# Latent attention and FP4 feed-forward of the last batches: an output product moved, SiLU on ScalarE, one link less

**Trace summary.** One profiled execution on the slowest core, in us unless ns is written; L12 is line 12 of the kernel. 1 busy time (PEld: TensorE's weight loads), 2 busy tenths in 40 slices (PEclk: granted clock), 3 DMA queues, 4 the chain that ended last, 5 costly groups with the idle time before them and its releaser, 6 DMA issues.

```text
span 776.4 us, 18451 instructions; the slowest of 8 cores (771.9 to 776.4 us)
## 1 busy us (share of the span) xinstructions
PE 709.0 (91%) x5797; PEld 598.5 (77%) x5797; DVE 483.2 (62%) x1381; ACT 384.9 (50%) x985; POOL 132.7 (17%) x218
## 2 busy tenths in 40 slices
PE   6999899989999899999999997897999999999854
PEld 5777899877788799998888886685777777777632
DVE  2898567698888776764343434672545656755763
ACT  2677433265665522224434334355777777766620
POOL 2211242200000122111000004551002111201110
PEclk8999999999999999999999999799999999999895
DMA  8950000000000030000000000000000000000000
GB/s 156 321 193 2 2 1 2 2 1 2 1 1 2 2 110 1 3 1 2 2 1 1 2 1 2 1 1 2 2 1 2 2 1 8 2 1 8 1 8 7
DMA packets 4373, 16.72 MB, mean 22 GB/s; under 512 B 684, under 2 KB 3309, under 8 KB 3514
## 3 DMA queue, kind: packets, MB, share of 16 engines
q1 hardware_dynamic: 4138, 15.48, 7.0%
q10 hardware_dynamic: 144, 0.08, 0.1%
HBM read 15.03 MB, written 0.52 MB: 20 GB/s over the span
## 4 chain that ended last, share of the span: by engine, by line
PE 68%; DVE 12%; issue 11%; ACT 4%; POOL 3%; DVEq 1%; DMA 0%; POOLq 0%; ACTq 0%
PE banks L1130 8%; PE banks L297 6%; PE banks L1142 4%; PE banks L805 4%; PE banks L237 4%; PE banks L848 4%; PE banks L219 3%; PE banks L226 3%; PE banks L223 2%; PE banks L275 2%; POOL r_ex L1019 2%; PE banks L825 2%; PE banks L255 2%; PE banks L320 2%; PE banks L798 2%
## 5 line engine op out<-in xcount | busy, mean ns | idle before, releaser
L1130 PE MATMUL banks<-part_xn_t,w 128*128 128x128 f32 x768 | 101.5, 275 | 0.0
L1130 PEld LDWEIGHTS banks<-part_xn_t,w 128*128 128x128 f32 x768 | 93.4, 192 | 0.2 <-issue 0.2
L64 POOL TENSOR_SCALAR rstd<-moments 128x1 f32<-128x1 f32 x64 | 12.2, 190 | 460.3 <-DVE moments L58 460.0
L1142 PE MATMUL banks<-w,part_h 128*128 128x128 f32 x512 | 74.7, 279 | 0.0
L297 PE MATMUL banks<-constants,part_probs 128*77 128x128 f32 (+1 forms) x512 | 73.4, 279 | 0.2 <-issue 0.2
L297 PEld LDWEIGHTS banks<-constants,part_probs 128*77 128x77 f32 (+1 forms) x512 | 60.9, 149 | 9.6 <-issue 8.0
L1142 PEld LDWEIGHTS banks<-w,part_h 128*128 128x128 f32 x512 | 64.8, 192 | 0.8
L1019 POOL TENSOR_TENSOR r_ex<-constants,r_shifted 128x8 f32<-128x8 f32 (+1 forms) x24 | 50.8, 2116 | 71.8 <-DVE r_shifted L1015 71.8
L656 DVE TENSOR_REDUCE part_peak<-banks 128x4 f32<-128x820 f32 (+1 forms) x48 | 44.8, 933 | 26.4 <-PE banks L275 22.3
L1274 DVE SCALAR_TENSOR_TENSOR x_all<-banks,part_gates,x_all 128x128 f32<-128x128 f32 x128 | 44.3, 346 | 21.2 <-PE banks L1142 16.1
L485 ACT ACTIVATE part_probs<-banks,part_minus_peak 128x205 f32<-128x205 f32 x128 | 53.3, 432 | 2.4 <-DVE part_minus_peak L665 2.4
(11 more groups left out here) (243 smaller groups left out, 1561.1 us busy)
## 6 DMA issues: line engine op xcount, KB each, us to landing
w<-in_w SPq DMA_DIRECT2D x1, 3076.0 KB, 23.5
w<-in_w SPq DMA_DIRECT2D x1, 2064.0 KB, 16.4
w<-in_w SPq DMA_DIRECT2D x1, 2060.0 KB, 15.2
w<-in_w SPq DMA_DIRECT2D x1, 2049.5 KB, 29.1
w<-in_w SPq DMA_DIRECT2D x1, 2049.0 KB, 11.2
w<-in_w SPq DMA_DIRECT2D x1, 1160.0 KB, 31.3
x_all<-in_x SPq DMA_DIRECT2D x4, 128.0 KB, 11.3
out_x<-x_all SPq DMA_DIRECT2D x4, 128.0 KB, 1.7
```

The lines of the kernel that those rows point to most:

```text
L1130: last = nc.tensor.matmul(up(n)[:, j * 128:(j + 1) * 128], w_in[:, col:col + 128], xn_t[b % 2][:, :], start=True, stop=True)
L1142: last = nc.tensor.matmul(down[m % 2][:, i * 128:(i + 1) * 128], h[m % 4][:, (2 * i + c) * 128:(2 * i + c + 1) * 128], w_out[:, (u * PER + ...
```

**Timings so far.**

- Median time: 778.33 us
- Profiled execution, its own time: 778.0 us
- Span of its slowest core (core 2): 776.4 us
- Spans of the eight cores: 771.9 to 776.4 us
- Busy: TensorE / VectorE / ScalarE / GpSimd: 709.0 / 483.2 / 384.9 / 132.7 us
- Mean granted TensorE clock of core 2: 0.968

**Computes.**

```python
# layer 3 attention: keys and values are the context and the latents (x) together
q = (lat @ Wq); k = (kv_input @ Wk); v = (kv_input @ Wv)
alphas = softmax(q * SCALE @ k.T)                 # 16 heads of 64
x = x + (alphas @ v) @ Wo
...
def fp4_quant_dequant(x):                         # blocks of 16 along the last axis
    scale = maximum(max(abs(xb)) / 6.0, 1e-12)
    xn = xb / scale
    return _GRID[searchsorted(_MID, abs(xn))] * sign(xn) * scale
# layer 3 feed-forward: width 128, hidden width 352; weights are quantised too
gate = fp4_linear(x, w_gate); y = fp4_linear(x, w_up)
x = x + fp4_linear(silu(gate) * y, w_down)
```

**Change tried.** The output product of batch 6 goes from step 32 to the end of step 30, and its addition to x with it. For batches 5, 6 and 7 ScalarE computes SiLU itself, where it computed a tanh of which a VectorE instruction then made the SiLU; that instruction is gone there. A one-element SiLU stands in step 32 behind ScalarE's second gap. The quantiser loses a link: the factor 1 - 2^-24 is applied in the product that makes the ratio, in every batch, for x and for h, and in the weights. Batches 5 and 6 have other PSUM banks, and batch 5 no longer waits for batch 4's end. Links of batches 4 to 7 stand in other gaps; in a gap VectorE takes later batches first.

```diff
+    LAST_BUT_ONE = (2, 3)
...
@@ -187,8 +188,10 @@
     def in_slot(b, g, s, run):
 
         for i in turns.present[b]:
-            if AT[i] == (g, s):
+            if AT[i] == (g, s) and not (layer == 3 and b == NB):
                 run(b - 2 if i == 0 else b if i in VALUES else b + 1, i, before(b, i))
+        if layer == 3 and (b, g, s) == (NB - 1, *LAST_BUT_ONE):
+            run(NB - 2, 0, before(NB, 0))
...
@@ -463,6 +466,8 @@
         in_slot(b, g, 1, evacuate_act)
         if guest:
             guest.scalar(act, i, 1)
+        if layer == 3 and i == G * NB:
+            nc.scalar.activation(exp_first[:, :], k.ident[:, 0:1], ACT.Silu)
         in_slot(b, g, 2, evacuate_act)
         if i >= 2:
...
-    OPS = 9
+    OPS = 8
...
             ins = v.reciprocal(inverse, scale)
         elif i == 3:
 
-            ins = v.tensor_scalar(inverse, inverse, 1.0 - 2.0 ** -24, None, ALU.mult)
+            ins = v.scalar_tensor_tensor(out=blocks(ratio), in0=wide(inverse), scalar=1.0 - 2.0 ** -24, in1=blocks(src), op0=ALU.mult, op1=ALU.mult)
         elif i == 4:
-            ins = v.tensor_tensor(blocks(ratio), blocks(src), wide(inverse), ALU.mult)
+
+            ins = v.tensor_scalar(magic.bitcast(U32), ratio.bitcast(U32), 0x7F800000, None, ALU.bitwise_and)
         elif i == 5:
-
-            ins = v.tensor_scalar(magic.bitcast(U32), ratio.bitcast(U32), 0x7F800000, None, ALU.bitwise_and)
+            ins = v.tensor_scalar(magic, magic, 1.0, 0.5 * 1.5 * 2.0 ** 23, ALU.max, ALU.mult)
         elif i == 6:
-            ins = v.tensor_scalar(magic, magic, 1.0, 0.5 * 1.5 * 2.0 ** 23, ALU.max, ALU.mult)
+            ins = v.tensor_tensor(ratio, ratio, magic, ALU.add)
         elif i == 7:
-            ins = v.tensor_tensor(ratio, ratio, magic, ALU.add)
-        elif i == 8:
             ins = v.tensor_tensor(ratio, ratio, magic, ALU.subtract)
         else:
             return v.tensor_tensor(blocks(out), blocks(ratio), wide(scale), ALU.mult)
...
-    XT, XT_OUT, GATE, TANH, SILU, UP, H, QH = 15, 16, 17, 18, 19, 20, 21, 22
-    HT, HT_OUT, Y, ADDED, LINKS = 32, 33, 35, 36, 37
+    XT, XT_OUT, GATE, TANH, SILU, UP, H, QH = 14, 15, 16, 17, 18, 19, 20, 21
+    HT, HT_OUT, Y, ADDED, LINKS = 30, 31, 33, 34, 35
...
+    BANKS = [(5, 5)] * (NB - 3) + [(7, 7), (5, 1), (2, 3)]
...
-    vector_at[NB - 3] |= {SILU: (4, 5), H: (5, 1), QH: (5, 1), QH + 1: (5, 2), QH + 2: (5, 2), QH + 3: (5, 3), QH + 4: (5, 3), QH + 5: (5, 4),
-                          QH + 6: (5, 4), QH + 7: (5, 4), QH + 8: (5, 5), QH + 9: (5, 5), ADDED: (6, 5)}
-    tensor_at[NB - 3] |= {GATE: (4, 2), UP: (5, 2), HT: (6, 0), Y: (6, 2)}
-    scalar_at[NB - 3] |= {HT_OUT: (6, 1)}
-    vector_at[NB - 2] |= {STATS: (0, 2), MOMENTS: (0, 3), NORMED: (0, 4), QX: (0, 4), QX + 1: (0, 4), QX + 2: (0, 4), QX + 3: (0, 4), QX + 4: (1, 0),
-                          QX + 5: (1, 0), SILU: (2, 3), H: (2, 4), QH: (2, 5), QH + 1: (3, 0), QH + 2: (3, 0), QH + 3: (3, 1), QH + 4: (3, 2),
-                          QH + 5: (3, 3), QH + 6: (3, 3), QH + 7: (3, 4), QH + 8: (3, 5), QH + 9: (3, 5), ADDED: (4, 4)}
-    tensor_at[NB - 2] |= {XT: (1, 3), GATE: (2, 1), UP: (2, 1), HT: (3, 3), Y: (4, 0)}
-    scalar_at[NB - 2] |= {XT_OUT: (1, 2), TANH: (2, 2), HT_OUT: (3, 2)}
-    pool_at[NB - 2] |= {QX + 6: (0, 1), QX + 7: (0, 1), QX + 8: (0, 1), QX + 9: (0, 1)}
-    vector_at[NB - 1] |= {STATS: (-2, 0), MOMENTS: (-2, 0), NORMED: (-2, 2), QX: (-2, 2), QX + 1: (-2, 3), QX + 2: (-2, 4), QX + 3: (-2, 5), QX + 4: (-1, 0),
-                          QX + 5: (-1, 1), QX + 6: (-1, 2), QX + 7: (-1, 3), QX + 8: (-1, 4), QX + 9: (-1, 4), SILU: (0, 0), H: (0, 1), QH: (0, 1),
-                          QH + 1: (0, 2), QH + 2: (0, 2), QH + 3: (0, 3), QH + 4: (0, 3), QH + 5: (0, 3), QH + 6: (0, 4), QH + 7: (0, 4), QH + 8: (0, 5),
-                          QH + 9: (0, 5), ADDED: (1, 2)}
-    tensor_at[NB - 1] |= {XT: (-1, 0), GATE: (-1, 2), UP: (-1, 2), HT: (1, 0), Y: (1, 1)}
-    scalar_at[NB - 1] |= {XT_OUT: (-1, 0), TANH: (-1, 1), HT_OUT: (1, 0)}
-    pool_at[NB - 1] = {VARIANCE: (-2, 1), ROOT: (-2, 1)}
...
+    vector_at[NB - 4] = {STATS: (1, 0), MOMENTS: (1, 0), NORMED: (1, 0), QX: (1, 0), QX + 1: (1, 4), QX + 2: (1, 4), QX + 3: (2, 0),
+                         QX + 4: (2, 5), SILU: (5, 0), H: (5, 1), QH: (5, 2), QH + 1: (5, 3), QH + 2: (5, 4), QH + 3: (5, 5), QH + 4: (6, 0),
+                         QH + 5: (6, 1), QH + 6: (6, 2), QH + 7: (6, 3), QH + 8: (6, 4), ADDED: (8, 0)}
+    tensor_at[NB - 4] = {XT: (4, 0), GATE: (4, 3), UP: (5, 2), HT: (7, 2), Y: (7, 3)}
+    vector_at[NB - 3] = {STATS: (0, 4), MOMENTS: (0, 4), NORMED: (0, 5), QX: (0, 5), QX + 1: (1, 0), QX + 2: (1, 5), QX + 3: (2, 5),
+                         QX + 4: (2, 5), H: (5, 4), QH: (5, 5), QH + 1: (5, 5), QH + 2: (5, 5), QH + 3: (5, 5), QH + 4: (5, 5),
+                         QH + 5: (5, 5), QH + 6: (5, 5), QH + 7: (5, 5), QH + 8: (6, 0), ADDED: (7, 0)}
+    tensor_at[NB - 3] = {XT: (4, 0), GATE: (4, 3), UP: (5, 2), HT: (6, 0), Y: (6, 3)}
+    scalar_at[NB - 3] = {XT_OUT: (4, 1), TANH: (5, 0), HT_OUT: (6, 1)}
+    pool_at[NB - 3] = {VARIANCE: (0, 1), ROOT: (0, 1), QX + 5: (1, 0), QX + 6: (1, 1), QX + 7: (1, 1), QX + 8: (1, 1)}
+    vector_at[NB - 2] = {STATS: (0, 2), MOMENTS: (0, 3), NORMED: (1, 0), QX: (1, 2), QX + 1: (1, 4), QX + 2: (1, 4), QX + 3: (1, 4),
+                         QX + 4: (1, 4), H: (2, 2), QH: (2, 3), QH + 1: (2, 5), QH + 2: (3, 3), QH + 3: (3, 5), QH + 4: (3, 5),
+                         QH + 5: (3, 5), QH + 6: (3, 5), QH + 7: (3, 5), QH + 8: (3, 5), ADDED: (5, 0)}
+    tensor_at[NB - 2] = {XT: (1, 3), GATE: (2, 3), UP: (2, 3), HT: (4, 0), Y: (4, 0)}
+    scalar_at[NB - 2] = {XT_OUT: (1, 2), TANH: (2, 2), HT_OUT: (4, 0)}
+    pool_at[NB - 2] = {VARIANCE: (-2, 0), ROOT: (-2, 0), QX + 5: (-2, 0), QX + 6: (-2, 1), QX + 7: (-2, 1), QX + 8: (-2, 1)}
+    vector_at[NB - 1] = {STATS: (-2, 1), MOMENTS: (-2, 1), NORMED: (-2, 2), QX: (-2, 2), QX + 1: (-2, 3), QX + 2: (-2, 4), QX + 3: (-1, 0),
+                         QX + 4: (-1, 1), QX + 5: (-1, 2), QX + 6: (-1, 3), QX + 7: (-1, 4), QX + 8: (-1, 4), H: (0, 2), QH: (0, 3),
+                         QH + 1: (0, 3), QH + 2: (0, 3), QH + 3: (0, 4), QH + 4: (0, 5), QH + 5: (1, 1), QH + 6: (1, 3), QH + 7: (1, 4),
+                         QH + 8: (1, 4), ADDED: (1, 4)}
+    tensor_at[NB - 1] = {XT: (-1, 1), GATE: (-1, 3), UP: (-1, 3), HT: (1, 2), Y: (1, 3)}
+    scalar_at[NB - 1] = {XT_OUT: (-2, 2), TANH: (-1, 1), HT_OUT: (1, 0)}
+    pool_at[NB - 1] = {VARIANCE: (-2, 0), ROOT: (-2, 0)}
...
+    def links_before(b, op):
+
+        if b >= NB - 2:
+            return {UP: TANH, TANH: SILU}.get(op, op - (op > UP))
+        return op - (b == NB - 3 and op >= UP)
+
     def before_op(engine, b, op):
 
-        late = {UP: TANH, TANH: SILU, SILU: UP} if b >= NB - 2 else {}
-        after(engine, b, late.get(op, op))
...
     def bank(b):
-        return k.psum[:, 5 if b < NB - 2 else 2 * (b - NB + 2), :]
+        return k.psum[:, BANKS[b][0], :]
 
     def bank_up(b):
-        return bank(b) if b < NB - 2 else k.psum[:, 2 * (b - NB + 2) + 1, :]
+        return k.psum[:, BANKS[b][1], :]
...
         i = op - first
+        first = links_before(b, first)
         if i == 0:
             after(engine, b, first)
...
         elif op == H:
-            ins = nc.vector.scalar_tensor_tensor(out=h[t][:, :], in0=bank_up(b)[:, 0:F], scalar=0.5, in1=silu[t][:, :], op0=ALU.mult, op1=ALU.mult)
+            ins = nc.vector.scalar_tensor_tensor(out=h[t][:, :], in0=bank_up(b)[:, 0:F], scalar=0.5 if b < NB - 3 else 1.0, in1=silu[t][:, :],
+                                                 op0=ALU.mult, op1=ALU.mult)
...
-            elif b < NB - 2:
+            elif b < NB - 3:
                 after(pe, b - 1, LINKS)
-            else:
-                for signal, value in prev.released[2 * (b - NB + 2)]:
+            elif b != NB - 2:
+                for signal, value in prev.released[BANKS[b][0]]:
                     pe.wait_ge(signal, value)
             last = nc.tensor.transpose(bank(b)[:, 0:128], xq[t][:, :], k.ident)
...
             if b >= NB - 2:
-                for signal, value in prev.released[2 * (b - NB + 2) + 1]:
+                for signal, value in prev.released[BANKS[b][1]]:
...
         elif op == TANH:
-            link(nc.scalar.activation(silu[t][:, :], bank(b)[:, 0:F], ACT.Tanh, scale=0.5), b)
+            if b < NB - 3:
+                link(nc.scalar.activation(silu[t][:, :], bank(b)[:, 0:F], ACT.Tanh, scale=0.5), b)
+            else:
+                link(nc.scalar.activation(silu[t][:, :], bank(b)[:, 0:F], ACT.Silu), b)
         else:
             whole = F // 128 * 128
...
     def vector_gap(dve, i, gap):
-        for b in range(NB):
+        for b in reversed(range(NB)):
             for op, at in vector_at[b].items():
```

(24 more changed lines are left out.)

**Effect.** The edit saved 0.51% of the run time.

The changed kernel takes 774.1 us (median) where the kernel before takes 778.45 us in the same series; the ratio is 0.9949, with a 95% interval of 0.9934 to 0.9964, so it is faster by 2.8 to 5.1 us. Medians here are of all executions; the ratios take those alone in which no die of the chip ran slowly. The profiled execution took 774.1 us, with a span of 772.5 us on its slowest core (core 1) and of 768.5 to 772.5 us over the eight.

What follows compares the result with a forecast made beforehand. From the last scores on, a serial chain, mostly VectorE's instructions in fixed order, was taken as the bound. Terms of 1.5, 0.9 and 0.62 + 0.29 us made 3.3 us, plus about 1 us earlier: 774.0 us, between 770.8 and 776.6.

Steps and rivals of the forecast that it cites:

- The addition of batch 7's attention output comes about 1.5 us sooner, and its product becomes the limit: After the last scores: batch 5 losing SiLU (0.62 us), one link (0.29), last link moved behind (0.44), batch 6's product gone.
- 0.9 us between the addition and the quantised x: In the 8.4 us stretch where links of batches 6 and 7 alternate: one link less, fewer of batch 6's between.
- SiLU's instruction and the link in batch 7's own chain, 0.62 + 0.29 us: Behind batch 7's quantised x: its SiLU instruction on VectorE (0.62 us) and quantiser link (0.29 us) go entirely.
- The missing link gives some tenths in each of the earlier batches, about 1 us in all ahead of the drain: In the earlier batches: some tenths each, about 1 us in all, estimated from the link's 0.29 us.
- The load of SiLU's table is hidden: In step 32: the table load fits where ScalarE idles 2.15 us, so it was expected to cost nothing.
- The moved product is hidden in step 30: In step 30: batch 6's output product, moved there from step 32, was expected to be hidden.
- the moved product delaying the last scores: Part of the strongest slower case: product and addition delay last scores by 2.0 us; ends about 780 us; slower 0.05.

**Why the prediction was right in its number and wrong in some of its terms.**

The main cause of the gain is the drain behind the last scores, which is bound by VectorE's links in their fixed order: from the scores of step 30 to batch 7's last addition it takes 42.12 us where it took 46.71 us, 4.59 us less (sums of medians over the cores). Of this, 4.18 us stand behind the scores of step 31 when cores with TensorE at full clock are compared: 1.80 us up to the addition of batch 7's attention output, 1.47 us from there to the quantised x and 0.91 us from there to the end. In steps 12 to 24, 2.02 us were given back by the new order within a gap; 0.83 us less before the latent attention and 0.34 us less in steps 24 to 30 make it 3.74 us in all, beside a measured 3.97 us (ratio 0.9949, interval 2.8 to 5.1 us). The forecast of 774.0 us met 774.1 us by luck, as two errors nearly cancelled: 3.3 us were expected in the drain and 1 us ahead of it, where the kernel lost 0.85 us instead.

- *The addition of batch 7's attention output comes about 1.5 us sooner, and its product becomes the limit.* The size was 1.80 us, from the scores of step 31 with TensorE at full clock (16.65 us before). SiLU on ScalarE brought 0.52 us of it, the missing link 0.45 us, the new places, banks and order 0.75 us, and the moved product under 0.1 us. The limit is as said in three cores only, the two slowest among them, in which VectorE waits 0.60 to 1.66 us for that product; in the other five VectorE's own links are still the limit. The moved product has next to no part in the gain: without the move, all else as changed, the kernel took 773.62 us (ratio 0.996). Moved alone, in the kernel before, it let the addition come 0.72 us sooner after the scores of step 31, but step 30 became some 1.5 us longer in the six cores with a low clock in it, and the time stayed (ratio 1.0004).
- *0.9 us between the addition and the quantised x.* It was 1.47 us; the term was too small. SiLU and the missing link gave 0.47 us, the new places and order 1.00 us. Moving four of batch 6's links out of that stretch too took 1.28 us more off it, but 1.07 us came back behind it, and the kernel took 773.86 us. The two batches share VectorE, and what the one gains in a gap the other may have to pay.
- *SiLU's instruction and the link in batch 7's own chain, 0.62 + 0.29 us.* From the quantised x to the end 15.14 us became 14.23 us: 0.91 us, as in the sum.
- *The missing link gives some tenths in each of the earlier batches, about 1 us in all ahead of the drain.* This step failed, by what it left out. The link itself, with VectorE's order as it was, does give 0.41 us in steps 12 to 24 and 0.53 us before the latent attention. But the diff also turns the order of the batches within a gap, for all steps, and the prediction gave that no price. In step 12 the later batch's normalisation, which waits for GpSimd's standard deviation, came to stand ahead of the earlier batch's SiLU; SiLU started 2.49 us after the moments instead of 1.13 us, and the up product and the next scores waited 0.85 us for it. Steps 12 to 24 took 82.24 us instead of 80.22 us. With the old order up to step 24 alone they took 79.79 us, and the kernel 771.83 us. The Trainium skill, "PSUM — Partial Sum Buffer", section "Engine vs sequencer instructions", calls the queues of VectorE, ScalarE and GpSimd strict first-in first-out; the rows agree: the tanh that SiLU needs was done at 606.67 us, and SiLU was taken at 608.14 us, behind a normalisation that waited until 607.48 us.
- *The load of SiLU's table is hidden.* It is, but for some 0.1 us: it takes 1.28 us, in 2.15 us of idle time, and the copy behind it starts 0.21 us behind the product that it reads instead of 0.10 us.
- *The moved product is hidden in step 30.* In the six cores at full clock it is: it took 2.05 us, and the scores of step 31 came 5.59 to 5.61 us after those of step 30 (5.57 us without it). In the two slowest cores it is not: at a lower clock it took 3.15 and 2.90 us, and those scores came 7.16 us after those of step 30. Without the move they came after 5.57 us at a low clock too. So the moved product delaying the last scores, which the prediction gave as a way to the other side, did come in part, 1.6 us in two cores.

So the product, SiLU, the link and the new places are not equal partners. SiLU on ScalarE and one link less, with everything else as before, took 773.45 us (ratio 0.9955) and thus came as far as the whole change: the move, the new places and the order bring a further 1.83 us behind the scores of step 31 at full clock (37.85 to 36.02 us), and the order within a gap costs 2.45 us (79.79 to 82.24 us) ahead of it. Of the 0.83 us before the latent attention some 0.2 us are the clock's: four cores of the kernel before have 0.80 of it between 475 and 500 us (core 2) and take 466.07 to 466.19 us, the other four 0.86 (core 0) and 464.82 to 465.72 us, and the changed kernel, with 0.86 (core 1), 464.13 to 465.28 us. How the rest arises was not followed further.

**What to carry to other kernels.**

When two chains share an engine with a fixed order, a rule that says which goes first acts wherever they meet, not only in the stretch for which it was made: look for the instruction that waits for another engine, and see what stands behind it. Here an order made for the drain cost 2 us in the steady steps, and limiting it to the last steps gave 2.45 us there. Idle time into which work is moved may have had a use: in step 30 TensorE's idle time took up its low clock, and with the product in it the same low clock cost 1.6 us. And stretches are compared at the same clock: the medians over the cores put 1.05 us down to the moved product, and under 0.1 us of it is left when cores at full clock are compared.

**What was not expected of the hardware.**

TensorE's clock in step 30 differs from core to core with the same instructions. In the changed kernel the moved product took 2.05 us in six cores and 3.15 and 2.90 us in two. The windows of core 1, where it is slow (length, then busy time and instructions of TensorE, weight loads, VectorE, ScalarE and GpSimd, granted clock, share of DMA, GB/s):

```profile
720.00:725.00 5.00, 3.57 (x36) 2.58 (x34) 4.29 (x10) 3.08 (x11) 0.00 (x0) 1.00 0.02 5
725.00:728.00 3.00, 2.63 (x26) 2.00 (x26) 2.46 (x5) 1.18 (x4) 0.00 (x0) 0.83 0.00 0
728.00:731.20 3.20, 3.20 (x20) 3.16 (x19) 0.94 (x3) 2.15 (x9) 0.00 (x0) 0.63 0.01 3
```

and of core 7, where it is not:

```profile
720.00:722.50 2.50, 0.72 (x7) 0.48 (x6) 1.68 (x8) 2.05 (x10) 0.00 (x0) 1.00 0.00 0
722.50:724.70 2.20, 2.18 (x26) 1.67 (x26) 1.99 (x5) 0.83 (x2) 0.00 (x0) 1.00 0.00 0
724.70:729.00 4.30, 4.20 (x39) 3.78 (x37) 3.30 (x9) 3.20 (x12) 0.64 (x1) 1.00 0.01 2
```

Both idle for about 1.8 us ahead of the scores of step 30; in core 7 the granted clock stays at 1.00 (2.4 GHz), in core 1 it falls to 0.63 on the mean of the third window. With the old order up to step 24, which leaves the instructions of step 30 as they are, the way from these scores to the next took 7.09 to 7.17 us in every core. What decides between the two levels in that step is open. With the moved product in the step it makes about 1.6 us, nearly as much as any single term of the change; without it, nothing: 5.57 us at 0.69 of the clock, as at 1.00.
